# Concatenation products and norms moved into the last batch of attention

**Profile.** One profiled execution on the slowest core, in us unless ns is written; L12 is line 12 of the kernel. 1 busy time (PEld: TensorE's weight loads), 2 busy tenths in 40 slices (PEclk: granted clock), 3 DMA queues, 4 the chain that ended last, 5 costly groups with the idle time before them and its releaser, 6 DMA issues.

```text
span 1491.6 us, 27057 instructions
## 1 busy us (share of the span) xinstructions
PE 1312.0 (88%) x11442; PEld 615.8 (41%) x11442; DVE 1000.6 (67%) x1654; ACT 609.7 (41%) x1076; POOL 225.2 (15%) x170
## 2 busy tenths in 40 slices
PE   4799999999999999935859999997989999998788
PEld 3343434434344443322324554454434455454343
DVE  7766677676767777467866688877545777546642
ACT  5255555555556564445413333332234232332220
POOL 5576445454400000000000000000000000000000
PEclk9699999999999999967878999998999999998889
DMA  7868655565522200000213433333123343332101
GB/s 261 319 244 316 249 203 202 202 220 200 199 104 89 118 2 1 2 28 29 70 44 110 111 121 93 108 113 112 63 81 121 100 121 117 97 124 90 60 15 43
DMA packets 52632, 182.62 MB, mean 122 GB/s; under 512 B 6496, under 2 KB 6880, under 8 KB 50464
## 3 DMA queue, kind: packets, MB, share of 16 engines
q1 hardware_dynamic: 50928, 178.58, 34.7%
q0 software_dynamic: 576, 2.10, 0.4%
q10 hardware_dynamic: 1008, 0.23, 0.1%
HBM read 148.37 MB, written 32.51 MB: 121 GB/s over the span
## 4 chain that ended last, share of the span: by engine, by line
PE 66%; DVE 23%; ACT 4%; DMA 3%; issue 3%; SPq 1%; DVEq 0%; ACTq 0%
PE ps L752 14%; PE ps L593 13%; PE ps L533 6%; PE ps L580 6%; PE ps L564 6%; PE ps L676 4%; PE ps L791 3%; PE ps L882 3%; DVE arena L1505 3%; DVE arena L1502 3%; DMA arena<-norm_rows 2%; DVE arena L1310 2%; PE ps L946 1%; DVE arena L1340 1%; PE ps L659 1%
## 5 line engine op out<-in xcount | busy, mean ns | idle before, releaser
L1340 DVE TENSOR_REDUCE arena<-ps 128x1 f32<-128x802 f32 x256 | 248.4, 989 | 146.0 <-PE ps L564 144.5
L1051 ACT ACTIVATE arena<-ps 128x512 f32<-128x512 f32 (+1 forms) x416 | 228.7, 596 | 162.3 <-PE ps L580 160.2
L752 PE MATMUL ps<-arena,wh 128*128 128x512 f16 x1024 | 255.1, 406 | 10.5 <-ACT arena L1137 10.5
L752 PEld LDWEIGHTS ps<-arena,wh 128*128 128x128 f16 x1024 | 104.0, 104 | 144.8 <-issue 31.8
L580 PE MATMUL ps<-arena 104*128 104x512 f16 (+1 forms) x416 | 156.7, 388 | 0.3 <-ACT arena L1051 0.3
L593 PE MATMUL ps<-arena 128*32 128x256 f32 (+1 forms) x1664 | 134.2, 394 | 3.9 <-DVE arena L1359 3.9
L564 PE MATMUL ps<-arena 96*128 96x401 f16 x512 | 133.6, 345 | 4.6 <-issue 2.9
L593 PE MATMUL ps<-arena,ones 128*32 128x256 f32 (+1 forms) x1664 | 129.3, 383 | 0.0
L752 PE MATMUL ps<-arena,wl 128*128 128x512 f16 x512 | 121.0, 379 | 0.0
L465 POOL TENSOR_TENSOR wl<-wst,wh 128x1024 f16<-128x1024 f32 x50 | 107.4, 2148 | 4.2
L533 PE MATMUL ps<-arena 128*64 128x400 f32 (+1 forms) x512 | 103.5, 551 | 1.9 <-DVE arena L1322 1.6
(11 more groups left out here) (233 smaller groups left out, 1665.7 us busy)
## 6 DMA issues: line engine op xcount, KB each, us to landing
arena<-in_ctx SPq DMA_DIRECT2D x16, 3202.0 KB, 11.8
wst<-in_w SPq DMA_DIRECT2D x52, 512.0 KB, 7.4
wh<-w SPq DMA_DIRECT2D x46, 512.0 KB, 3.6
wl<-w SPq DMA_DIRECT2D x46, 512.0 KB, 4.5
arena<-norm_rows SPq DMA_DIRECT2D x64, 256.0 KB, 4.9
w<-wh SPq DMA_DIRECT2D x48, 256.0 KB, 4.2
w<-wl SPq DMA_DIRECT2D x48, 256.0 KB, 5.2
norm_rows<-arena SPq DMA_DIRECT2D x16, 256.0 KB, 2.0
```

Of the source, the lines that this page charges most:

```text
L752: last = mm(bank(j), a[:, c, j % 2, :], b[:, c, :], start=(k == 0), stop=(k == 3 * VC - 1))
L1051: f(pr[k % 2][0:nk, 512 * q:512 * q + 512], ps[0:nk, n % 2, :], ACT.Exp, scale=SC).then_inc(s_exp, 1)
L1340: V.tensor_reduce(mxp[:, n // 2, n % 2:n % 2 + 1], ps[:, o:o + 2, 0:KB], AX.XY, ALU.max).then_inc(s_itemfree, 1)
```

**Timings so far.**

| what | us |
|---|---|
| median of three runs | 1499.44 |
| the profiled execution, its own time | 1493.38 |
| its span in the trace | 1491.6 |
| TensorE busy | 1312.0 (88%) |
| VectorE busy | 1000.6 (67%) |
| ScalarE busy | 609.7 (41%) |
| TensorE busy in 600 to 640 us of the span | 38.83 of 40 |
| TensorE busy in 640 to 700 us | 20.56 of 60 |
| TensorE busy in 700 to 800 us | 70.91 of 100 |
| TensorE busy in 800 to 860 us | 57.52 of 60 |

**Reference program.**

```python
x = x + xattn(layernorm(x), ctx, ctx, w_q, w_kv, w_concat)
x = x + attn(layernorm(x), W_in, dw_weight, dw_bias, W_bc, W_out, skip, A_log, dt_bias)
x = x + ffn(layernorm(x), prototypes, B, A, bias, temp)

def xattn(...):                       # 16 heads of 32, keys and values shared by the heads
    ...
    return softmax(q k / sqrt(32)) v @ w_concat

def attn(...):                        # 32 heads of 32, state of 32
    gate, value_raw, params = split(x @ W_in.T)
    value = silu(conv over 4 positions of value_raw + bias)
    dt = clip(softplus(params[..., 0] + dt_bias), 1e-4, 0.1);  kd = 0.5 * sigmoid(params[..., 1])
    Bz, Bx, Cz, Cx = normalised rows of (value @ W_bc.T)
    # step by step: S = 1 / (1 + dt kd + dt^2 A)
    #   z = S (z - dt A s + dt Bz u);  s = s + dt z + dt Bx u;  y = Cz z + Cx s
    return (y + skip * value) * silu(gate) @ W_out.T
```

**Change tried.** Seven of the eight concatenation products (`cat`), with residual, norm and transpose (`turn`) of their tiles, now stand in the key tiles of attention's last batch. The scale of a row is made on ScalarE by Ln and Exp instead of Sqrt and a reciprocal. The transposes of four tiles write four banks in the order of the batches, and one contiguous copy for each bank (`x_half`) replaces the scattered copies. Behind attention the value products take four banks for the first half instead of two and start before the last tile's norm; the parameters, the spreading of coefficients and the convolution are interleaved. Coefficients of the first recurrence have a buffer of their own (`coef0`), both sets of coefficients are made ahead of the groups, and group 1 makes all its products before it needs the recurrences. The rest of the diff renames and moves functions.

```diff
+CAT_AT = {0: 0, 1: 1, 2: 2, 3: 3, 5: 4, 6: 5, 7: 6}
+TURN_AT_END = {3: 0, 4: 1, 5: 2, 6: 3, 8: 4, 9: 5, 10: 6}
+HALF_AT = {8: 0}
+VBANK = ((0, 1, 4, 5), (4, 5))
...
+            def cat(t):
+
+                if t == 0:
+                    weights_there(pe, 1)
+                pe.wait_ge(s_oh, 2 * t + 2)
+                pe.wait_ge(s_ol, 2 * t + 2)
+                wait(pe, s_x1, t)
+                if t == 7:
+                    pe.wait_ge(s_pvfree, B)
+                w_hi, w_lo = (w[:, 1, :].rearrange("p (c n) -> p c n", c=DC) for w in (wh, wl))
+                k = 0
+                for a, b in ((oth, w_hi), (oth, w_lo), (otl, w_hi)):
+                    for c in range(DC):
+                        last = mm(bank(cat_bank(t)), a[:, c, t * P:(t + 1) * P], b[:, c, :], start=(k == 0), stop=(k == 3 * DC - 1))
+                        k += 1
+                last.then_inc(s_y, 1)
+
+            def turn(t):
+
+                half, i = divmod(t, 4)
+                pe.wait_ge(ln_sems[2][2], t + 1)
+                if half and i == 0:
+                    pe.wait_ge(ln_sems[2][4], 4)
+                    pe.wait_ge(ln_sems[2][5], 4)
+                for c in range(DC):
+                    last = mm(bank(4 + c).rearrange("p (t b) -> p b t", b=HB)[:, 2 * i:2 * i + 2, :], xn_b[:, t % 2, c * P:(c + 1) * P],
+                              ident[:, :], start=True, stop=True)
+                last.then_inc(ln_sems[2][3], 1)
...
+                    if b == B - 1 and kt in CAT_AT:
+                        cat(CAT_AT[kt])
+                    if b == B - 1 and kt in TURN_AT_END:
+                        turn(TURN_AT_END[kt])
                     pv(b, kt)
                     if b + 1 < B:
                         if UNITS_AT[kt] > 1:
                             s1(b + 1, n + 1)
                         if kt == TURN_AT:
                             turn_max(b + 1)
-
-
-            weights_there(pe, 1)
-            Wc = wh[:, 1, :].rearrange("p (c n) -> p c n", c=DC), wl[:, 1, :].rearrange("p (c n) -> p c n", c=DC)
-            for t in range(8):
...
+            def value(hf, v):
+
+                if v == 0:
+                    if hf == 0:
+                        pe.wait_ge(ln_sems[2][4], 4)
+                        pe.wait_ge(ln_sems[2][5], 4)
+                    else:
+                        pe.wait_ge(s_yv, NG)
+                        pe.wait_ge(s_lg, NG)
+                        pe.wait_ge(s_xld, 32)
+                if hf == 0 and v == 0:
+                    pe.wait_ge(s_exp, 2 * KT * B)
+                if hf == 0 and v == 2:
+                    pe.wait_ge(ln_sems[3][4], 4)
+                    pe.wait_ge(ln_sems[3][5], 4)
+                wait(pe, s_cv, 8 * hf + v - len(VBANK[hf]) + 1)
+                wide(hf, 0, v, bank(VBANK[hf][v % len(VBANK[hf])]), s_vp)
+
+            def dt_turn():
+
+                pe.wait_ge(s_pdr, 1)
+                pe.wait_ge(s_x1, 8)
+                for b in range(HB):
+                    bp, e = divmod(b, 2)
+                    last = mm(ps[T * e:T * e + T, 2, 64 * bp:64 * bp + 64], one_batch(cp[0:64, 1, :], b),
+                              ident[0:64, 0:64], start=True, stop=True)
+                last.then_inc(s_dt, 1)
+
             params(0)
+            value(0, 0)
+            cat(7)
+            value(0, 1)
+            turn(7)
+            value(0, 2)
             params(1)
+            value(0, 3)
+            value(0, 4)
+            dt_turn()
+            for m in range(4):
+                spread(0, m)
+            for v in range(5, VC):
+                value(0, v)
+            for m in range(4):
+                spread(1, m)
             for hf in range(2):
...
                     u = later_spread(hf, g)
+                    first = hf == 0 and g == 1
                     bc(g, 0)
+                    if first:
+                        bc(g, 1)
+                        bc(g, 2)
+                        bc(g, 3)
                     values(g)
                     if g > 1:
                         outputs(g - 2)
@@ -827,17 +875,15 @@
                         pe.wait_ge(s_utc, NG * hf + g + 1)
                         spread(u, 0)
                         spread(u, 1)
-                    bc(g, 1)
+                    if not first:
+                        bc(g, 1)
                     if u is not None:
                         for m in range(2, 4):
                             spread(u, m)
-                    bc(g, 2)
-                    bc(g, 3)
+                    if not first:
+                        bc(g, 2)
+                        bc(g, 3)
                     ss(g)
-                    if hf == 0 and g == 0:
-                        pe.wait_ge(s_utc, 1)
-                        for m in range(4):
-                            spread(1, m)
                     if u is not None:
                         pe.wait_ge(s_bcc, 4 * u + 4)
...
+            def scale_row(t):
+
+                act.wait_ge(ln_sems[2][0], t + 1)
+                link(f(std[:, t:t + 1], rstd[:, t:t + 1], ACT.Ln))
+                f(rstd[:, t:t + 1], std[:, t:t + 1], ACT.Exp, scale=-0.5).then_inc(ln_sems[2][1], 1)
+
+            def x_half(half, c):
+
+                act.wait_ge(ln_sems[2][3], 4 * half + 4)
+                f((xbh, early_h)[half][:, c, :], ps[:, 4 + c, :], ACT.Copy, scale=XS).then_inc(ln_sems[2 + half][4], 1)
...
+                    if b == B - 1 and kt in CAT_AT:
+                        scale_row(CAT_AT[kt])
+                    if b == B - 1 and kt in HALF_AT:
+                        for c in range(DC):
+                            x_half(0, c)
...
+            act.wait_ge(s_wlo, PIECES - 2)
+            last_tap(0, 0)
+            scale_row(7)
             params(0)
+            last_tap(0, 1)
+            for c in range(DC):
+                x_half(1, c)
+            last_tap(0, 2)
             params(1)
+            last_tap(0, 3)
+            act.wait_ge(s_prod, 1)
+            link(f(prod_inv, prod[:, HB:HB + HT], ACT.Ln))
+            f(prod_inv, prod_inv, ACT.Exp, scale=-1.0).then_inc(s_inv, 1)
+            act.wait_ge(s_inv, 1)
+            for e in range(2):
+                own = slice(32 * e, 32 * e + 32)
+                f(growth[0:32, e, :], prod[own, 0:HT], ACT.Copy)
+                last = f(growth[64:96, e, :], prod_inv[own, :], ACT.Copy)
+            last.then_inc(s_grow, 1)
+            act.wait_ge(s_dt, 1)
+            f(dtt, ps[:, 2, 0:256].rearrange("p (b h) -> p b h", b=4), ACT.Copy, scale=-1.0).then_inc(s_dtc, 1)
+            for m in range(4):
+                spread(0, m)
+            for v in range(VC):
+                silu(0, v)
+                if v + 4 < VC:
+                    last_tap(0, v + 4)
+            for m in range(4):
+                spread(1, m)
...
+            def attn_residual(t):
+
+                dve.wait_ge(s_y, t + 1)
+                V.scalar_tensor_tensor(x[:, t, :], ps[:, cat_bank(t), :], UNS, x[:, t, :], ALU.mult, ALU.add).then_inc(s_x1, 1)
+                dve.wait_ge(s_x1, t + 1)
+                link(V.bn_stats(stats[:, t, :], x[:, t, :]))
+                link(V.bn_aggr(mv[:, t, :], stats[:, t, :]))
+                V.tensor_scalar(rstd[:, t:t + 1], mv[:, t:t + 1, 1], EPS, None, ALU.add).then_inc(ln_sems[2][0], 1)
+
+            def attn_normal(t):
+
+                dve.wait_ge(ln_sems[2][1], t + 1)
+                wait(dve, ln_sems[2][3], t - 1)
+                V.tensor_scalar(xn_b[:, t % 2, :], x[:, t, :], mv[:, t, 0:1], rstd[:, t:t + 1], ALU.subtract,
+                                ALU.mult).then_inc(ln_sems[2][2], 1)
+
+            def x_half(half, c):
+
+                dve.wait_ge(ln_sems[2 + half][4], c + 1)
+                V.scalar_tensor_tensor((xbl, early_l)[half][:, c, :], ps[:, 4 + c, :], XS, (xbh, early_h)[half][:, c, :],
+                                       ALU.mult, ALU.subtract).then_inc(ln_sems[2 + half][5], 1)
...
+                    if b == B - 1:
+                        if kt in CAT_AT:
+                            attn_residual(CAT_AT[kt])
+                        if kt in HALF_AT:
+                            for c in range(DC):
+                                x_half(0, c)
+                        if kt - 1 in CAT_AT:
+                            attn_normal(CAT_AT[kt - 1])
...
+            conv(0, 0)
+            attn_residual(7)
+            conv(0, 1)
+            attn_normal(7)
+            for c in range(DC):
+                x_half(1, c)
+            conv(0, 2)
+            params(lambda: conv(0, 3))
+            for v in range(3 + 1, VC):
+                conv(0, v)
+                split_value(0, v - 3 - 1)
+            for v in range(VC - 3 - 1, VC):
+                split_value(0, v)
+            start(0)
+            recur(0, 0, TH)
+            dve.wait_ge(s_xst, 32)
+            recur(1, 0, TH // 4)
+            scaled(0, 0)
+            recur(1, TH // 4, 3 * TH // 4)
```

(156 more changed lines are left out.)

30 lines of the change are left out of this document (6 added, 24 removed).

**Predicted.** TensorE limits attention; from its end to the first group's vectors a chain through all engines sets the pace. Those vectors begin near 765 instead of 793.4 us, 28 us saved to the end: 1471 us, range 1454 to 1487.

**Outcome.** The kernel now needs 0.6% less time.

The changed kernel took 1491.41 us (median of seven runs, 1483.39 to 1495.3) against 1498.69 us for the kernel before in the same seven rounds. The ratio is 0.994, interval 0.9911 to 0.9969: 0.6% faster, some 7 to 9 us, where 28 us were forecast, and outside the stated range of 1454 to 1487 us. The kernel before had medians of 1495.44 and 1499.52 us beside the experiments, so runs of different rounds are compared by their ratios.

The account below looks back on a forecast made before the run.

Parts of the forecast that it names:

- Moving work into a busy engine hides nothing: Attention's last batch: seven concatenation products (18.2 us) and seven transposes move in, no work is removed, attention ends 26 us later.
- The term for the new waits: Attention's last batch: ScalarE's scale between exponentials needs residual and statistics first; 9 us of stalls, attention ends near 655 us.
- The prediction's way to a worse outcome: Scale steps stall attention's last batch 4 us at each of nine places; attention ends near 682 us, time about 1500 us.
- The chain of the last tile: Behind attention: only the last tile needs residual, norm, transpose and split; second parameters end near 675 instead of 681 us.
- The terms behind: Second parameters to group 0's vectors: convolution overlap gains 12 to 13 us; no coefficient wait (10.0 us), norm rows another 15.
- The groups give nothing back: Groups behind the start of group 0's vectors: they keep their pace, so the 28 us saved last to the end.

**Why the prediction was wrong.**

**The main cause.** The change placed small steps of a chain where they held other work back or stood behind it in an engine's program, on the way to the first group product. That product was forecast near 717 us, 13 us earlier than before; it began at 737.65 us, 8 us later than before. Behind it the change gains 15.5 us as forecast, which leaves the 7.5 us measured. Two places account for 19 of the 20.7 us between forecast and trace. One is the scale of a row, two operations of 0.20 us, in front of the exponentials of the last batch, for which 9 us had been allowed where 18 were lost: with it alone one key tile later, the kernel's ratio to the one before fell from 0.994 to 0.986 (1476.3 us). The other is the order behind attention, where the last tile's product, residual and norm stand among two value products and their convolutions, 10 us for which nothing had been allowed: with the last tile first, and nothing else altered, the ratio was 0.987 (1477.1 us). With both corrections the kernel took 1464.7 us, 2.2% under the kernel before, and its first group product began at 709.7 us.

**Moving work into a busy engine hides nothing: right.** The prediction said that attention would end later by what moves in. With the seven products and norms put back behind attention, and all else kept, the kernel took 1478.5 us, about 12 us less by the ratios than with them in the last batch. Spread in the batch they put attention's end off by 43.7 us; in a row behind it, pipelined over two banks, they took 28.0 us. The difference is the wait for the scale and not the move as such: with the scale one key tile later the spread form took 1476.3 us, the same within the noise.

**The term for the new waits: the first step that failed, by its size.** I had seen that the scale stands between exponentials, and allowed 9 us beside the 26 us of work that moves in, for an end of attention near 655 us. It was 664 us, so the term measured 17.7 us (43.7 less 26). Of these the scores waited 11.1 us and the transposes 2.7 us. The run that moved the scale shortened the last batch by 13.3 us (63.6 to 50.3), 2 us more than the scores' own waits: TensorE's idle time there fell by 9.9 us, and its busy time for the same 372 matmuls from 49.8 to 46.4 us, at mean granted clocks of 0.92 and 0.93. Why its own work became shorter stays open. The prediction's way to a worse outcome had the right mechanism too, with 4 us at each of nine places; the diff has seven such scales in the last batch.

**The chain of the last tile: the second step that failed, by its mechanism.** I summed its operations as if they followed its product directly, and had the second parameters end at 675 us, 20 us behind attention; they ended at 694.2 us, 30 us behind it. Of the 19 us, 9 are the later end of attention and 10 are this step. The programs of the engines put other work in between. A value product of 2.7 us stands ahead of the tile's concatenation product, the convolution of value 0 ahead of the residual, and ScalarE's four operations for the first parameters (674.6 to 677.2 us) and the convolution of value 1 ahead of the norm. The norm had all it needed at 674.6 us and ran at 680.1 us. With this order turned round, the time from attention's last product to the second parameters' products fell from 27.4 to 16.3 us. I had read the diff's lists for what they contain and not for their sequence.

**The clock's part.** TensorE was idle 6.1 and 3.3 us while it waited for that tile, and the granted clock was 0.50 in the work behind each of the two waits. The transposes took 2.07 us there and 1.16 us with the last tile first; the next value product took 5.28 us and 2.75 us. The loads of that product's weights start 0.43 us apart (687.28, 687.71, 688.13 us). The Trainium skill, "TensorE: Matmul & The Clock Gate", in its part on the clock gate, gives 426.7 ns from one matmul of 512 columns to the next on the cold clock of 1.2 GHz; this trace agrees. Together this is 3.4 of the 11 us that the order cost, a consequence of the waits and not a cause of its own: with the last tile first the waits were 0.4 and 0.7 us and the clock stayed at 1.00.

**The terms behind: right.** From the end of the second parameters to the first group product I forecast 42 us and the trace has 43.4 (694.2 to 737.65); from there to group 0's vectors 48 us, and it has 48.2, where the kernel before had 63.7. This last stage is where the gain comes from. With the coefficients of the second recurrence, the scaling of the norm rows and group 1's products put back in their old places, it took 62.5 us and the kernel 1501.1 us, slower than the kernel before (ratio 1.0035, interval 1.0014 to 1.0056).

**The groups give nothing back: borne out for the two corrections, not shown for the change itself.** From the start of group 0's vectors to the end of the trace it is 704.6 us in the changed kernel and 703.2 to 704.6 us in the four runs that moved the scale, put the last tile first, did both, or put the seven tiles behind attention again; the vectors of these five start from 756.5 to 785.8 us. So what is saved ahead of the groups comes out at the end, and no change of the clock in the group stage is needed to explain it. The single trace of the kernel before has 698.3 us there, and the run with the second recurrence's coefficients made late again 700.6 us. Whether the change costs some microseconds in its groups is therefore open; what speaks against it is that the medians gained 7.3 us, as much as the start of the vectors.

**Still open.** How much of the gain behind the first group product belongs to the coefficients, how much to the norm rows and how much to group 1's order was not separated. Nor was it tested how much the clock alone costs, as every run that kept it up also took the wait away.

**What to carry to other kernels.**

When a chain is moved into a loop, ask at each engine what its next instruction waits for, and what stands behind it: an operation of 0.2 us that waits for another engine passes its wait on to all that follows in its queue, so place it one turn later. Cost a new chain by each engine's program order, not by the sum of its operations. And expect nothing from moving work to an engine that is already full there (here 1476 us in the better order inside the batch and 1478 us behind it, no difference beyond the noise); what pays is to start what a later stage waits for (coefficients, a trip through memory) under work that does not need it.

**What the runs showed of the hardware.**

The two operations on 128x1 elements that make a scale on ScalarE take 0.20 us each, a third of an exponential of 512 elements (0.59 us); the cost in the last batch was the waiting in front of them.

A copy on ScalarE of 128x512 elements from float32 to float16 took 2.52 us where it wrote them scattered by batch, and 0.61 us where it wrote them in a row. The order of the batches was made instead by the transposing matmuls, which wrote their results eight float32 apart and took 1.05 us for eight matmuls at a granted clock of 1.00 (from 632.30 us), no longer than the 1.06 us of before with results in a row (from 643.43 us, the same clock).

Ln and Exp in place of Sqrt also kept ScalarE free of table loads: before, one of 1.28 us stood at 623.07 us and one at 675.38 us, and in the changed kernel there is none between 590 us and 720.63 us. The Trainium skill, "ScalarE: Activation LUTs", section on table sets, says that ln and exp share a set and sqrt has another; this trace agrees.
